# Two transformer layers with experts: the second layer's choice of experts made in two parts

### Which function is being tuned?

```python
xn = _layernorm(x)                      # after layer 0; (8192, 128)
logits = xt @ gate_w.T                  # (8192, 8); xt is xn normalised rows
probs = softmax(logits, axis=-1)
top_w, top_i = top_k(probs, 2)
top_w = top_w / (top_w.sum(-1, keepdims=True) + 1e-09)
...
out = (sel * top_w[:, :, None]).sum(axis=1)   # sel: outputs of the two chosen experts
```

### What was edited?

Layer 1 no longer makes the softmax before the choice. A new function `choose` scales the logits, takes the largest, subtracts it into a separate tile, and finds both best experts from the logits themselves, for tiles 0 to 47 as soon as their twelve gate groups are done and then for tiles 48 to 63. The weights come from the exponential of the difference of the two best logits, with the sum of all exponentials for the small term. ScalarE makes that exponential after the first of its projection copies. The 16 late rows are normalised after the row indices, with a semaphore of their own that GpSimd waits for ahead of its second part. The counts on TensorE come after five projections instead of seven.

```diff
-ROWS_PARTS = 4
+ROWS_PARTS = 3
-COUNTS_AT = 7
+COUNTS_AT = 5
...
+        s_xnl = sem("late_layer1_rows_ready")
...
                         plink(pool.tensor_copy(XN[:, j0:j1, D].bitcast(u32), tags[:, k, j0:j1]))
+                        if layer == 1 and part == 1:
+                            pool.wait_ge(s_xnl, 1)
                         for j in range(j0, j1):
...
             for u in range(NT // 2):
+                if u == 1:
+                    act.wait_ge(s_rin, 3)
+                    act.activation(best[:, 4, :], best[:, 4, :], ACT.Exp).then_inc(s_ex, 1)
                 act.wait_ge(s_pps, u + 1)
...
-                    rt_X, ratio = rts[1][6], best[:, 5, :]
-                    dve.tensor_tensor(rt_X[:, 0:48, :], first, ratio[:, 0:48, None].to_broadcast([P, 48, E]), ALU.mult)
-                    link(dve.tensor_tensor(rt_X[:, 48:NT, :], rest, ratio[:, 48:NT, None].to_broadcast([P, 16, E]),
-                                           ALU.mult))
-                    link(dve.tensor_reduce(m1, rt_X, AX.X, ALU.max))
-                    link(dve.tensor_tensor(rt_X, rt_X, bt(m1, E), ALU.subtract))
+            def choose(j0, j1):
+
+                n = j1 - j0
+                L, oh1, oh2, t0, Mk, _, Xm = (a[:, j0:j1, :] for a in rts[1])
+                v1, v2, c1, c2, dl, ra = (best[:, i, j0:j1] for i in range(6))
+                logits = (psQ[:, 0:48 * E] if j0 == 0 else psA[:, 0:16 * E]).rearrange("p (j e) -> p j e", e=E)
+                ranks = rank8[:, None, :].to_broadcast([P, n, E])
+
+                def bn(ap):
+                    return ap[:, :, None].to_broadcast([P, n, E])
+
+                dve.wait_ge(s_gate, NG + j1 // 4)
+                link(dve.tensor_tensor(L, logits, bn(ra), ALU.mult))
+                link(dve.tensor_reduce(v1, L, AX.X, ALU.max))
+                link(dve.tensor_tensor(Xm, L, bn(v1), ALU.subtract))
+                if j1 == NT:
                     dve.sem_inc(s_rin, 1)
-
-            def route_softmax():
-                rt_L, rt_X = rts[1][0], rts[1][6]
-                dve.wait_ge(s_ex, 2)
-                link(dve.tensor_reduce(m1, rt_X, AX.X, ALU.add))
-                link(dve.reciprocal(m2, m1))
-                link(dve.tensor_tensor(rt_L, rt_X, bt(m2, E), ALU.mult))
+                for v, c, oh in ((v1, c1, oh1), (v2, c2, oh2)):
+                    if oh is oh2:
+                        link(dve.tensor_reduce(v, L, AX.X, ALU.max))
+                    link(dve.tensor_tensor(t0, L, bn(v), ALU.is_equal))
+                    link(dve.tensor_tensor(t0, t0, ranks, ALU.mult))
+                    link(dve.tensor_reduce(c, t0, AX.X, ALU.max))
+                    link(dve.tensor_tensor(oh, ranks, bn(c), ALU.is_equal))
+                    if oh is oh1:
+                        link(dve.scalar_tensor_tensor(out=L, in0=oh, scalar=-BIG, in1=L, op0=ALU.mult, op1=ALU.add))
+                link(dve.tensor_tensor(dl, v2, v1, ALU.subtract))
+                if j1 == NT:
+                    dve.sem_inc(s_rin, 1)
+                link(dve.tensor_tensor(Mk, oh1, oh2, ALU.add))
...
-                    link(dve.tensor_tensor(ta, m1, m2, ALU.add))
-                    link(dve.tensor_scalar(ta, ta, 1e-9, None, ALU.add))
-                    link(dve.reciprocal(tb, ta))
-                    dve.tensor_tensor(wt[:, 0, :], m1, tb, ALU.mult)
-                    link(dve.tensor_tensor(wt[:, 1, :], m2, tb, ALU.mult))
+                    dve.wait_ge(s_ex, 3)
+                    link(dve.tensor_reduce(m1, rts[1][6], AX.X, ALU.add))
+                    link(dve.scalar_tensor_tensor(out=m1, in0=m1, scalar=1e-9, in1=ta, op0=ALU.mult, op1=ALU.add))
+                    link(dve.tensor_scalar(m1, m1, 1.0, None, ALU.add))
+                    link(dve.reciprocal(wt[:, 0, :], m1))
+                    link(dve.tensor_tensor(wt[:, 1, :], ta, wt[:, 0, :], ALU.mult))
...
-            for j in range(48, NT):
-                t = norm_rows(j)
-            t.then_inc(s_xnr, 1)
-
-            route_scores(1)
-            route_softmax()
-            route_best(1, 0)
-            route_best(1, 1)
+            choose(0, TAGS_EARLY)
+            choose(TAGS_EARLY, NT)
             route_ranks(1)
             route_weights(1)
             route_offsets(1)
             route_rows(1)
+            for j in range(TAGS_EARLY, NT):
+                t = norm_rows(j)
+            t.then_inc(s_xnl, 1)
 
             dve.wait_ge(s_xnr, ROWS_PARTS)
+            dve.wait_ge(s_xnl, 1)
```

More of the change, by code:

```diff
@@ L1067, in be, with route_scores @@
                 return ap[:, None, :].to_broadcast([P, NT, E])
-            def route_scores(layer):
-                dve.wait_ge(s_gate, NG * (layer + 1))
+            def route_scores():
+                dve.wait_ge(s_gate, NG)
                 first = psQ[:, 0:48 * E].rearrange("p (j e) -> p j e", e=E)
                 rest = psA[:, 0:16 * E].rearrange("p (j e) -> p j e", e=E)
[L1073 to L1077, removed]
-                    rt_X, ratio = rts[1][6], best[:, 5, :]
-                    dve.tensor_tensor(rt_X[:, 0:48, :], first, ratio[:, 0:48, None].to_broadcast([P, 48, E]), ALU.mult)
-                    link(dve.tensor_tensor(rt_X[:, 48:NT, :], rest, ratio[:, 48:NT, None].to_broadcast([P, 16, E]),
-                                           ALU.mult))
-                    link(dve.tensor_reduce(m1, rt_X, AX.X, ALU.max))
-                    link(dve.tensor_tensor(rt_X, rt_X, bt(m1, E), ALU.subtract))
-                    dve.sem_inc(s_rin, 1)
@@ L1086, in route_softmax @@
-            def route_softmax():
-                rt_L, rt_X = rts[1][0], rts[1][6]
-                dve.wait_ge(s_ex, 2)
-                link(dve.tensor_reduce(m1, rt_X, AX.X, ALU.add))
-                link(dve.reciprocal(m2, m1))
-                link(dve.tensor_tensor(rt_L, rt_X, bt(m2, E), ALU.mult))
+                rt_L = rts[0][0]
+                dve.tensor_copy(rt_L[:, 0:48, :], first)
+                link(dve.tensor_copy(rt_L[:, 48:NT, :], rest))
+            def choose(j0, j1):
[11 more added lines that the diff above has]
+                if j1 == NT:
+                    dve.sem_inc(s_rin, 1)
+                for v, c, oh in ((v1, c1, oh1), (v2, c2, oh2)):
[11 more added lines that the diff above has]
+                link(dve.tensor_tensor(Mk, oh1, oh2, ALU.add))
@@ L1121, in route_ranks @@
                     dve.sem_inc(s_rin, 1)
-                link(dve.tensor_tensor(Mk, oh1, oh2, ALU.add))
+                    link(dve.tensor_tensor(Mk, oh1, oh2, ALU.add))
                 for e in range(E):
@@ L1268, in _ @@
                 first_rows(n)
-            route_scores(0)
+            route_scores()
             route_best(0, 0)
```

### What does the profiler show before the change?

How to read it: one execution, slowest core, us unless ns; L and a number is a source line. 1 busy time by engine, 2 the same in 40 slices (tenths; PEclk the granted TensorE clock), 3 DMA queues, 4 the chain that set the end, 5 groups by cost and what they waited for, 6 DMA issues and landing times.

```text
span 1208.4 us, 19116 instructions
## 1 busy us (share of the span) xinstructions
PE 1010.2 (84%) x6498; PEld 853.7 (71%) x6498; DVE 749.3 (62%) x976; ACT 573.9 (47%) x1502; POOL 768.4 (64%) x691
## 2 busy tenths in 40 slices
PE   5646787799999999999724789999889999999994
PEld 4512333367888888888614679999878889989984
DVE  7877999999999999999999764111220300000018
ACT  1300111157787778787514763000056666666651
POOL 4147766658888888888878247777624644544530
PEclk9868877899999999999956889999989999999997
DMA  9923323325556656565281033999949767777749
GB/s 284 381 82 132 121 96 126 117 80 167 168 168 176 178 171 178 163 182 171 84 320 71 35 100 96 323 319 316 314 129 306 210 203 204 198 207 200 201 151 351
DMA packets 120246, 226.04 MB, mean 187 GB/s; under 512 B 16961, under 2 KB 80405, under 8 KB 118102
## 3 DMA queue, kind: packets, MB, share of 16 engines
q1 hardware_dynamic: 102164, 188.45, 50.5%
q0 software_dynamic: 17600, 35.71, 8.1%
q10 hardware_dynamic: 386, 0.66, 0.2%
HBM read 157.33 MB, written 67.42 MB: 186 GB/s over the span
## 4 chain that ended last, share of the span: by engine, by line
PE 42%; POOL 22%; DVE 16%; DMA 10%; issue 7%; ACT 2%; SPq 0%; POOLq 0%; DVEq 0%; ACTq 0%
POOL BG L319 12%; PE ps L830 9%; PE ps L817 9%; POOL y_tok L525 9%; PE ps L859 9%; DMA FF<-sorted_x 4%; DVE BG L1166 3%; PE ps L961 2%; DMA TPB<-in_kpad 2%; DMA FF<-in_kpad 2%; PE ps L925 2%; PE ps L963 2%; PE ps L804 2%; POOL sorted_x L517 2%; PE ps L772 2%
## 5 line engine op out<-in xcount | busy, mean ns | idle before, releaser
L525 POOL DMA_INDIRECT y_tok<-FF,yidx x284 | 281.0, 990 | 193.5 <-ACT FF L605 130.8
L517 POOL DMA_INDIRECT sorted_x<-XN,idx x256 | 246.9, 964 | 95.0 <-issue 81.0
L830 PEld LDWEIGHTS ps<-FF 128*128 128x128 f32 x2272 | 266.4, 193 | 19.6 <-issue 9.0
L830 PE MATMUL ps<-FF 128*128 128x128 f32 x2272 | 278.5, 276 | 0.0
L817 PE MATMUL ps<-FF 128*128 128x256 f32 x1136 | 271.2, 382 | 0.0
L595 ACT ACTIVATE FF<-ps,FF 128x256 f32<-128x256 f32 x568 | 231.5, 474 | 25.9 <-PE ps L817 25.4
L817 PEld LDWEIGHTS ps<-FF 128*128 128x128 f32 x1136 | 205.8, 192 | 23.2 <-ACT FF L595 0.8
L319 POOL TENSOR_TENSOR BG<-TPB 128x2048 f32<-128x2048 f32 (+1 forms) x42 | 166.5, 3994 | 13.9 <-DVE BG L1192 13.5
L1360 DVE TENSOR_TENSOR BG<-BG,ps 128x512 f32<-128x512 f32 x16 | 10.5, 685 | 224.0 <-PE ps L995 223.8
L859 PE MATMUL ps<-BG,cst 128*128 128x512 f32 x176 | 106.0, 771 | 50.5 <-DVE BG L1166 50.5
L1206 DVE TENSOR_TENSOR BG<-ps,TPB 128x1024 f32<-128x1024 f32 x128 | 147.5, 1215 | 0.0
(11 more groups left out here) (208 smaller groups left out, 1429.4 us busy)
## 6 DMA issues: line engine op xcount, KB each, us to landing
FF<-in_moe SPq DMA_DIRECT2D x142, 514.0 KB
TPB<-in_kpad SPq DMA_DIRECT2D x22, 1024.0 KB, 7.7
sorted_x<-TPB SPq DMA_DIRECT2D x36, 520.0 KB, 4.4
FF<-sorted_x SPq DMA_DIRECT2D x142, 130.0 KB, 2.1
BG<-y_tok SPq DMA_DIRECT2D x12, 1024.0 KB, 9.9
FF<-in_kpad SPq DMA_DIRECT2D x10, 1024.0 KB, 7.7
y_tok<-FF,yidx POOLq DMA_INDIRECT x284
xt_d<-BG SPq DMA_DIRECT2D x16, 256.0 KB, 4.0
```

The lines of the kernel that those rows point to most:

```text
L517: pool.indirect_dma_start(sorted_x[layer], bass.IndirectOffsetOnAxis(ap=idx[:, k, j:j + 1], axis=0), XN[:, j, :], None).then_inc(s_sc[part ...
L525: pool.indirect_dma_start(y_d[layer], bass.IndirectOffsetOnAxis(ap=yidx[:, G % 4, r:r + 1], axis=0), ys[:, G % 4, r * D:(r + 1) * D], None ...
L830: t = pe.matmul(psY[:, r * P:(r + 1) * P], hT[:, G % 2, m, r * P:(r + 1) * P], wc[:, G % 4, HID + m * D:HID + (m + 1) * D], start=False, s ...
```

### How long did it take before?

| what | value |
|---|---|
| median of 3 runs | 1212.68 us (1210.67 to 1214.4) |
| the profiled execution | 1210.2 us, its span 1208.4 us |
| busy share: TensorE, VectorE, ScalarE, GpSimd | 84%, 62%, 47%, 64% |
| last gate matmuls end / first projection starts | about 685.1 us |
| one projection step at full clock (u = 5: 691.73 to 692.90) | 1.1 us |
| one projection step right after the idle time (u = 7: 701.71 to 703.79) | 2.1 us |
| ScalarE: copy of one projection, reversal of one group | 1.0 us, 0.6 us |
| VectorE: 16 late rows (layer 1), from 676.62 us | 4.19 us |
| end of the projections, by the chain of waits | 748.9 us |
| last scatter of layer 1 starts | 874.73 us |
| first expert matmul of layer 1, by the chain | 879.4 us |

### Did it help?

Change in run time: -0.33%.

The kernel after took 1209.12 us (median of 20 runs, 1202.98 to 1212.60), the kernel before 1211.87 us in the same session (20 runs, 1209.42 to 1214.42): a ratio of 0.9967, 95% interval 0.9957 to 0.9978, which is 4.0 us (2.7 to 5.2); the two medians lie 2.75 us apart. The profiled execution of after took 1202.98 us, the shortest of its 20, with a span of 1201.1 us. The first 2.1 us need not be the change's doing: in the four kernels of the experiments, which are the same as the kernel after up to there, the gate matmuls end anywhere from 683.14 to 686.57 us.

A forecast was written before the change was run, and what follows sets the result against it. The bound was the chain VectorE, TensorE's counts, then projections and GpSimd's scatter. Counts 6.1 us earlier became projections 4, indices 4.5 to 5 and experts about 4.2 us earlier: 1208.4 us, range 1205 to 1211.5.

The forecast's parts named there:

- The sum of the counts: VectorE, gate logits to counts: 48-tile part 8.6 us, last 16 tiles 4.6, scans and copy 1.8; counts 6.1 us earlier.
- ScalarE's wait: ScalarE waits for the last score differences (692.5), so the fifth projection starts near 694.5 us instead of 690.62.
- both shift together: Scatter, waiting on conv steps, and projections move together after the counts; experts start about 4.2 us earlier.
- the two followers: Behind TensorE's counts: projections, ending 4 us earlier, free the third conv matrix load; GpSimd's scatter lets the experts start.
- The way to slower: GpSimd's scatter: its 4.49 us gap comes from DMA queues; twice more of it gives 1217 us; slower had chance 0.05.

The follow-up runs named there:

- the four kernels of the experiments: Each the kernel after with one change: scatter late, 1.0022 of before; exponential and counts later, 0.9934; no scatter waits for projections, 0.9948; choice in one part, 0.9992.
- the three further kernels with the same choice: The kernel after with the scatter late (1.0022 of before), with exponential and counts later (0.9934), or without the scatter's waits for projections (0.9948).
- the six traces: One profiled execution each of the kernel before (median 1211.87 us), the kernel after (1209.12 us) and the four kernels of the experiments.

### Why was the prediction right, and where its steps were not?

The forecast was that layer 1's experts start 4.2 us earlier, and a time of 1208.4 us. The traces show 4.63 us (194.32 to 189.69 us from the last gate matmuls); the times show 4.0 us (2.7 to 5.2), a median of 1209.12 us and 0.9967 of before.

**The main cause, as measured:** the experts of layer 1 start when the last of 128 indirect scatters has landed and its rows are loaded, and these scatters run one behind the other on GpSimd, 1.27 us apart. From the first scatter to the first expert matmul it took 171.7 us before and 172.6 after, so the start of the scatter, at 22.61 us from the last gate matmuls before and 17.05 after, sets the time. When the scatter alone was started late again, at 25.06 us, with the projections left as early as in the kernel after, the experts started at 196.38 us and the kernel took 1.0022 of before.

**Which part of the change brought it.** Mostly the split: the choice of experts is made for the first 48 tiles while the logits of the last 16 are still to come. With the choice over all 64 tiles in one part, and the rest of the change kept, the scatter started at 20.57 us and the kernel took 0.9992 of before (0.9975 to 1.0009). The remaining 2.0 us of the earlier scatter came with the rest, in which fewer passes stand ahead of the counts since the softmax is gone; how the rest shares it was not tried. The split is not free: two parts took 13.5 us on VectorE (676.50 to 689.98) where one took 10.7, but 6.8 us of them (676.50 to 683.26) lie in time that VectorE would have waited for the last logits: with one part it started 0.27 us behind the last gate matmuls, which here is 683.26. That leaves 6.7 us behind this point instead of 10.7, and the counts came 4.0 us earlier. The extra 2.8 us have the form of a cost per instruction: a pass over 48 tiles took 0.56 us and one over 16 tiles 0.29, together 0.85, where one over 64 tiles took 0.69. The Trainium skill, in "VectorE: DVE Perf Modes", section "The TRN2 errata", gives (N + 151) / 0.96 ns for an fp32 tensor_tensor add over N elements and calls it exact at N of 512 and 2048. Worked out from it for 384, 128 and 512 elements, an estimate is 0.557, 0.291 and 0.691 us; the traces agree with it here, in which the passes are other operations than adds.

**The sum of the counts was about right.** The forecast had the counts handed over 9.5 us after the last gate matmuls, 15.0 us after the end of the twelfth gate group. From the first pass of the 48-tile part to the start of the copy of the counts it took 15.1 us in the kernel after and in the three further kernels with the same choice; their counts came 8.62 to 9.90 us after the last gate matmuls, by when the twelfth gate group came. The 48-tile passes took the 0.56 us that were read from the one pass of that size in the trace before.

**ScalarE's wait was foreseen; what it cost is open.** The forecast said that the fifth projection would start near 9.4 us from the last gate matmuls, behind the exponential of the score differences; it started at 8.43, with TensorE idle for 3.85 us. With the exponential moved two copies later and the counts after seven projections again, TensorE finished its projections 5.1 us earlier, and in the one trace the experts started only 0.26 us earlier; TensorE waited 8.55 us for the rows instead of 4.73. So the delay of the projections as such did not hold the experts. But the same edit ended GpSimd's wait for a projection step, the trace was the slowest of six runs, and the six took 0.9934 of before (0.9908 to 0.9959) where the change as made took 0.9967 (0.9957 to 0.9978): a cost of ScalarE's wait by way of the scatter is not excluded.

**The step that failed** is the forecast's last: that the scatter, since it waits on steps of the convolutions, and the projections "both shift together". The projections ended 3.06 us earlier (forecast 4), the scatter started 5.56 us earlier (forecast 4.5 to 5), and the start of the experts followed the scatter alone. Already in the kernel before the scatter's one recorded wait for a convolution step had cost it nothing beyond the usual 0.30 us, and TensorE had stood idle 6.61 us for sorted rows ahead of the first expert matmul; these rows would have ranked the two followers. What came between 5.56 and 4.63 was not forecast either: the earlier scatter met a wait for a projection step, 2.00 us idle at 709.44 us of which 0.30 is the usual gap, while the gap ahead of the 114th scatter was 0.56 us shorter than before (3.93 instead of 4.49). That 4.63 lies so near to 4.2 is in part luck: a scatter that started earlier than forecast and a wait that was not forecast offset each other. With GpSimd's waits for projection steps taken out the time was 0.9948 of before (0.9930 to 0.9967), an interval that overlaps that of the kernel after, so it is open whether the 1.7 us can be had.

**The way to slower** that the forecast named was that the 4.49 us gap in the scatter comes from the DMA queues and recurs twice more. It did not come to pass: the gap stayed one, 3.93 us in the kernel after. That DMA queues make it is not shown. The profile names no wait there, and in the kernel before the same gap stood in layer 0 with the DMA engines 0.35 busy (225.05 to 229.00 us) and in layer 1 with 0.94 (852.20 to 856.70).

### What carries over to other kernels?

When one result has two followers, read at the point where they meet which one had been waiting: the idle time ahead of the first expert matmul named the scatter before anything was changed. Splitting a chain of passes so that its larger part runs while the last inputs are made pays by the work that moves into the wait, less the fixed cost of each added instruction: here 6.8 us moved into the wait, 13 more passes and a small one cost 2.8 us, and the counts came 4.0 us forward (12.59 to 8.62). A step that starts earlier can run into waits that were already met before; look through those on its queue.

### What did the runs show of the hardware that was not expected?

In every one of the six traces GpSimd's 114th scatter of layer 1 comes behind a gap of 3.93 to 5.71 us for which the profile names no wait, and the others, but for those held by a wait or a copy, come about 0.30 us behind the one before. Layer 0 has it at its 114th scatter too, 3.95 to 4.38 us in the six traces; in the kernel before:

```profile
229.00 0.95 POOL L517 DMA_INDIRECT sorted_x<-XN,idx  x1 [3.95 <-issue]
```

In layer 1 the gap was 5.70 and 5.71 us in two of the three executions with the earliest scatters and 3.93 in the third, in which a wait for a projection had held the scatter 1.70 us. What makes the gap was not tried.

TensorE's granted clock fell after 3.85 us of idle time. The view by windows of the kernel after gives, for a stretch, its length, the busy time and instructions of each engine, the granted clock, the DMA share and GB/s:

```profile
685.00:690.00 5.00, 2.58 (x22) 2.31 (x20) 4.25 (x16) 1.96 (x4) 0.00 (x0) 1.00 0.00 0
690.00:695.00 5.00, 3.58 (x16) 3.43 (x17) 4.02 (x16) 4.57 (x6) 0.00 (x0) 0.55 0.00 2
701.00:706.00 5.00, 5.00 (x42) 4.81 (x41) 4.93 (x19) 5.00 (x8) 3.78 (x5) 1.00 0.44 126
```

It was 0.55 on average from 690 to 695 us, near the lower of its two levels of 1.2 and 2.4 GHz, and one projection step took 2.1 us (694.22 to 696.31). Where the idle time was 1.46 us, with ScalarE's exponential moved back, the next step took 1.1 us (689.19 to 690.30), as at the higher level. The fall need not lie in the idle time: with the scatter started late, TensorE's first matmul behind 4.68 us of idle time still took 0.38 us, where it took 0.59 behind the 3.85 us, and the clock was 0.59 on average over the next 1.8 us (693.90 to 695.70).

```profile
693.92 0.38 PE L926 MATMUL ps<-b,ones 128*128 128x512 bf16 x1 [4.68 <-ACT xT L701]
```
